# Mask table transferred amid the first projection weights, its copies ahead of the first softmax, and weight magnitudes summed by a ones matmul

## Chip, cores and metric

The kernel runs on one Trainium2 chip, on 8 of its cores. Each core computes 8 of the 64 images and holds all weights; no data pass between cores. The metric is the device time of the slowest core in microseconds (us).

## What is computed

A small vision transformer. Each 96x96 image becomes 36 patches and one class token (37 tokens of width 192). Then come four residual blocks: an attention of 12 heads of 64, a feed-forward block whose weights and activations are quantised, a rotary attention with erf weights, and a block of attention and mixture of experts. Cut to what matters here:

```python
embeds = einsum('bsp,pd->bsd', patches, W) + b + pos
h = h + attn(_layernorm(h))          # scores masked: causal
def weight_quant(w):
    scale = 1.0 / maximum(mean(abs(w)), EPS_Q)
    return clip(round(w * scale), -1, 1) / scale
h = h + ffn(_layernorm(h))           # bitlinear with weight_quant(w_in), weight_quant(w_out)
```

The change touches two things of this: how the mask of the first attention reaches its place, and how the sums behind the two means of `abs(w)` are formed over the 128 partitions. The result is the same.

## The kernel before

A core's 8 images are taken as 4 tiles (i = 0 to 3) of two images, 74 rows each; tiles 0, 1 and 2, 3 form two halves. Each engine runs a program of its own, and semaphores tie them. Outside the start, the order on each engine is written out by hand in the table `ORDER`: a token `name.tiles` calls a step for each of these tiles. So what stands behind a waiting step on its engine waits too.

The start, in the terms that the prediction uses:

- SyncE (SP) issues most transfers in one queue, in order: the patches `xp` in three pieces, the identity `ident`, the mask table `mask_in` (71 rows of 592 floats, L325), then the weights `w1` of the first attention in five column groups (L328, L329). Each group comes as a piece of 128 rows and one of 64 rows. In the profile `w1` is called `w`. ScalarE issues the patch weights `wtok` in three pieces (L838); semaphore `x2` stands for the third pieces of `xp` and `wtok` together.
- GpSimd (POOL) clears and fills small tiles, issues the DMAs of the position table, the biases `bqk` and `bv_t` (L364, L365), clears the unused parts of `w1` and `w3` (L367, L368, which the first projection waits for as `zeros`), sets the ones column of `V` (L370), and then computes 1/sqrt(variance) of each tile (`root_var`, L376 and L378).
- TensorE (PE) embeds the patches (L507), transposes the normalised rows (L517), and then forms queries and keys (`queries_keys0`, L527 and L528) of one half from the first four groups of `w1`: for each of the groups it waits for that group. Scores (L574 adds the mask, L578 the products) follow, then values (L531, L532; `values0`, fifth group), the transposes of the probabilities (L597), the weighted sum (`weighted0`, L608).
- VectorE (DVE) begins with a wait for `ident` and `mask_in` together (semaphore `fixed`), copies the mask into `query_rows` and `key_cols` (L1104, L1106) and the identity into bf16 (L1107), forms `posb` (L1109), and only then adds it to the embedded rows (L1143), takes the statistics (L1114, L1116) and normalises (L1120). `keys_out0` moves the keys out of PSUM (L1156), `softmax_in` (L1165, L1171) prepares the softmax.
- The sum of magnitudes: ScalarE (ACT) takes the absolute values of `win_in` and `wout_in` with a running sum for each partition (`wsum`, L852). POOL adds these over the partitions (`partition_all_reduce`, L407) behind the bias of the first half's residual (L402). DVE makes mean and reciprocal of it (L1180 to L1184), ACT scales the weights (`quant_scaled`, L858, 128x2048 and 128x768), DVE rounds them (L1189, L1193) for the feed-forward block.

## Time and profile before

| what | us |
|---|---|
| median of 3 runs | 266.73 (266.63, 266.73, 268.65) |
| the profiled execution, as the runs are timed | 265.15 |
| its span on the slowest core (core 2), first to last instruction | 263.4 |
| spans of the eight cores | 261.0 to 263.4 |
| PE busy in the span | 224.8 (85%) |
| DVE, ACT, POOL busy | 156.3, 126.1, 115.3 |

The span is what the trace covers; the 1.8 us beside it lie before the first and behind the last instruction. Times in the trace count from the span's start. The rows below name a line, an engine, the operation, the tile written and the tiles read; in square brackets stands how long the engine had been idle and what ended that ("issue": nothing that the profile shows). "PEclk" is the clock granted to PE as a share of 2.4 GHz: 0.50 is the lower of its two levels.

### The profile page before, as it was taken

To read this page: it belongs to the slowest core of one execution; us is meant where nothing else is said; L and a number is where in the kernel's file an instruction comes from. 1 tells how busy PE (TensorE), PEld (TensorE's weight loads), DVE (VectorE), ACT (ScalarE), POOL (GpSimd) and SP (SyncE) were. 2 spreads that over 40 slices of the span, in tenths; PEclk is the share of its full clock that TensorE was granted. 3 is DMA by queue.
4 is the path that set the end of the run, shared out by engine and by line. 5 is a ranking of instruction groups with operands and counts; after the bars stand their busy time and mean duration, and the time that the engine had idled before them with its cause. 6 is when DMAs were issued, how large, how long until landed. Compare 5 with 4: busy or idle time off the path is not lost.

```text
span 263.4 us, 4546 instructions; the slowest of 8 cores (261.0 to 263.4 us)
## 1 busy us (share of the span) xinstructions
PE 224.8 (85%) x1688; PEld 197.6 (75%) x1688; DVE 156.3 (59%) x369; ACT 126.1 (48%) x279; POOL 115.3 (44%) x157
## 2 busy tenths in 40 slices
PE   0951989999995659898889999975989999999994
PEld 0841956849971359696778999955979999999993
DVE  0006342119978855763961374477379999998574
ACT  1000135776159641913015595212787887785551
POOL 8302505106168631390531054124399888984000
PEclk9996899999998558999757997565699999999999
DMA  6999799300000000005000000600005533500001
GB/s 146 212 232 311 209 207 322 125 0 2 4 2 0 0 0 2 1 0 208 4 0 0 2 2 0 212 1 0 0 4 209 209 114 106 203 1 1 2 0 35
DMA packets 6677, 20.35 MB, mean 77 GB/s; under 512 B 1320, under 2 KB 3048, under 8 KB 6336
## 3 DMA queue, kind: packets, MB, share of 16 engines
q1 hardware_dynamic: 5840, 18.64, 22.3%
q0 software_dynamic: 384, 0.84, 1.9%
q10 hardware_dynamic: 432, 0.59, 0.9%
q8 instruction: 13, 0.21, 0.4%
q14 instruction: 8, 0.07, 0.1%
HBM read 19.84 MB, written 0.23 MB: 76 GB/s over the span
## 4 chain that ended last, share of the span: by engine, by line
PE 68%; DVE 12%; DMA 7%; ACT 5%; issue 4%; POOL 2%; SPq 1%; DVEq 0%; POOLq 0%; ACTq 0%
PE ps L778 13%; DMA mask_in<-in_masks_dram 7%; PE ps L676 6%; PE ps L527 6%; PE ps L528 5%; PE ps L787 3%; PE ps L792 2%; PE ps L608 2%; PE ps L789 2%; PE ps L788 2%; PE ps L791 2%; PE ps L737 2%; PE ps L713 2%; PE ps L624 2%; PE ps L691 2%
## 5 line engine op out<-in xcount | busy, mean ns | idle before, releaser
L1418 DVE TENSOR_TENSOR gl<-graw,gh 128x296 fp32r<-128x296 f32 x48 | 40.8, 851 | 7.0 <-ACT gh L1075 6.0
L448 POOL TENSOR_TENSOR e1l<-est,e1h 128x768 fp32r<-128x768 f32 x16 | 30.4, 1922 | 24.8 <-ACT e1h L981 24.8
L778 PE MATMUL ps<-xT,e1h 128*128 128x296 f32 x144 | 36.1, 315 | 0.0
L778 PE MATMUL ps<-xT,e1l 128*128 128x296 f32 x96 | 28.8, 310 | 0.0
L527 PE MATMUL ps<-xf,w 128*128 128x148 f32 x108 | 26.7, 334 | 2.1 <-ACT xf L842 1.8
L1069 ACT ACTIVATE graw<-ps 128x296 f32<-128x296 f32 x48 | 20.1, 419 | 17.4 <-PE ps L778 17.2
L376 POOL TENSOR_TENSOR vare<-mv,eps_ln 74x1 f32<-74x1 f32 x24 | 5.5, 229 | 50.9 <-DVE mv L1116 50.7
L778 PEld LDWEIGHTS ps<-xT,e1h 128*128 128x128 f32 x144 | 26.1, 200 | 0.2 <-issue 0.2
L528 PE MATMUL ps<-xf,w 128*128 128x148 f32 x108 | 25.5, 323 | 0.0
L1411 DVE TENSOR_TENSOR graw<-graw,ps 128x296 f32<-128x296 f32 x48 | 21.6, 452 | 2.3 <-PE ps L804 2.3
L527 PEld LDWEIGHTS ps<-xf,w 128*128 128x128 f32 x108 | 20.3, 225 | 3.0 <-ACT xf L842 2.7
L1075 ACT CAST gh<-graw 128x296 fp32r<-128x296 f32 x48 | 20.9, 435 | 2.8 <-DVE graw L1411 1.9
L1165 DVE TENSOR_REDUCE peak<-ps 74x12 f32<-74x888 f32 x8 | 8.6, 1075 | 19.9 <-PE ps L737 10.9
L528 PEld LDWEIGHTS ps<-xf,w 128*128 128x128 f32 x108 | 20.3, 223 | 0.0
L778 PEld LDWEIGHTS ps<-xT,e1l 128*128 128x128 f32 x96 | 19.3, 201 | 0.0
L676 PEld LDWEIGHTS ps<-V,Pt 74*74 74x74 f32 x192 | 17.6, 184 | 2.0 <-DVE Pt L1309 1.9
L676 PE MATMUL ps<-V,Pt 74*74 74x17 f32 x192 | 17.8, 243 | 1.5 <-DVE Pt L1309 1.5
L517 PE MATMUL ps<-ident,y 74*128 74x74 f32 x32 | 5.6, 288 | 15.6 <-DVE y L1120 11.2
L454 POOL TENSOR_TENSOR e<-est,e 128x384 fp32r<-128x384 f32 x16 | 17.4, 1089 | 0.0
L517 PEld LDWEIGHTS ps<-ident,y 74*128 74x128 f32 x32 | 4.2, 177 | 17.4 <-issue 7.8
L787 PE MATMUL ps<-gh,e 128*128 128x296 f32 x48 | 15.4, 322 | 1.2 <-DVE gl L1418 1.2
L507 PE MATMUL ps<-wtok,xp 128*74 128x192 f32 x48 | 10.7, 398 | 6.2 <-DMA xp<-in_x_dram 6.2
(192 smaller groups left out, 545.3 us busy)
## 6 DMA issues: line engine op xcount, KB each, us to landing
est<-in_moe_dram SPq DMA_DIRECT2D x8, 768.0 KB, 5.7
est<-in_moe_dram SPq DMA_DIRECT2D x8, 576.0 KB, 6.7
w<-in_w_dram SPq DMA_DIRECT2D x1, 1152.0 KB, 11.7
win_in<-in_win_dram SPq DMA_DIRECT2D x1, 1024.0 KB, 8.3
w<-in_w_dram SPq DMA_DIRECT2D x5, 192.0 KB, 7.0
xp<-in_x_dram SPq DMA_DIRECT2D x3, 296.0 KB, 5.7
wtok<-in_wtok_dram ACTq DMA_DIRECT2D x3, 192.0 KB, 6.8
wo<-in_wo_dram SPq DMA_DIRECT2D x1, 576.0 KB, 13.7
```

Source lines behind the costliest of these rows:

```text
L448: nc.gpsimd.tensor_tensor(e1l[:, c, :], raw, e1h[:, c, :].bitcast(F32), ALU.subtract).then_inc(W["el"], 1)
L454: nc.gpsimd.tensor_tensor(e2[:, k, D + K1:2 * D], raw[:, :, 0:K0], e2[:, k, 0:K0].bitcast(F32), ALU.subtract).then_inc(W["el"], 1)
L507: mm = nc.tensor.matmul(ps[0:R, 2 * i, 0:D], xp[:, k, cols(i)], wtok[:, k, :], start=(k == 0), stop=(k == NK - 1))
L527: nc.tensor.matmul(ps[:, bank, a:a + HALF], w[:, 0, c:c + 128], xf[:, 0, at], start=True, stop=False)
L528: return nc.tensor.matmul(ps[:, bank, a:a + HALF], w[:, 1, c:c + 128], xf[:, 1, at], start=False, stop=True)
L676: mm = nc.tensor.matmul(ps[0:R, 2 * i, n * (HE + 1):(n + 1) * (HE + 1)], Pt1[:, i, n * R:(n + 1) * R], V1[:, i, n, :], start=True, stop=True)
L778: mm = nc.tensor.matmul(ps[:, j % 4, 0:N], wt, xT[:, k, :], start=(n == 0), stop=(n == 4))
L787: nc.tensor.matmul(ps[:, 4, 0:N], w2[:, k, 0:K0], high, start=first, stop=False)
L1069: nc.scalar.activation(graw[:, j % RING, :], ps[:, j % 4, 0:N], ACT.Gelu).then_inc(X["gelu"], 1)
L1075: nc.scalar.copy(gh[:, j % 3, :], graw[:, j % RING, :]).then_inc(X["gh"], 1)
L1411: nc.vector.tensor_tensor(graw[:, j % RING, :], graw[:, j % RING, :], ps[:, 6 + j // FM % 2, 0:N], ALU.mult).then_inc(X["gate"], 1)
L1418: nc.vector.tensor_tensor(gl[:, j % 3, :], graw[:, j % RING, :], gh[:, j % 3, :].bitcast(F32), ALU.subtract).then_inc(X["gl"], 1)
```

## The change

Four edits go together.

1. The mask table is issued behind the first two groups of `w1` instead of ahead of them, with a semaphore of its own; `ident` gets its own too.
2. DVE no longer starts with the three copies. They form a step `masks.0` between the keys of the first half and the first softmax.
3. POOL fills a tile `ones` (128x128), and waits for `x2` ahead of the DMA of `bv_t`. This wait stands ahead of all that POOL does next: the clearing of `w1` and `w3`, the ones of `V`, and `root_var`.
4. The partition sum on POOL goes. PE multiplies `ones` with `wsum` in a step `quant.0` between the transposes of tile 1 and the values of tile 2; it writes two spare columns of PSUM bank 0, so it waits until ACT has taken the transposed probabilities of tile 0 out of this bank (`pt` 2). DVE reads the sums from PSUM. On ACT `quant_scaled` moves from ahead of the values of tiles 2 and 3 (`scores0.2`) to behind them, and `weighted0` waits for the reciprocal.

```diff
 ORDER "tensor":
-        qk0.1 scores0.01 turn0.0 qk0.3 turn0.1 scores0.23 weight0.01 ...
+        qk0.1 scores0.01 turn0.0 qk0.3 turn0.1 quant.0 scores0.23 weight0.01 ...
 ORDER "vector":
-        qk0_out.1 softmax0.01 qk0_out.3 turn0.1 softmax0.23 ...
+        qk0_out.1 masks.0 softmax0.01 qk0_out.3 turn0.1 softmax0.23 ...
 ORDER "scalar":
-        ... turn0_out.01 weight0.1 scores0.2 exp0.23 ...
+        ... turn0_out.01 scores0.2 weight0.1 exp0.23 ...
@@ sync
-            sp.dma_start(ident[:, :], t["ident"]).then_inc(IN["fixed"], 16)
-            sp.dma_start(mask_in[:, :], t["masks"]).then_inc(IN["fixed"], 16)
+            sp.dma_start(ident[:, :], t["ident"]).then_inc(IN["ident"], 16)
             for c in range(5):
...
+                if c == 1:
+                    sp.dma_start(mask_in[:, :], t["masks"]).then_inc(IN["masks"], 16)
@@ gpsimd
+            nc.gpsimd.memset(ones[:, :], 1.0).then_inc(C["ones"], 1)
             nc.gpsimd.dma_start(bqk[:, :], t["b_qk"]).then_inc(IN["bias"], 16)
+            pool.wait_ge(IN["x2"], 32)
             nc.gpsimd.dma_start(bv_t[:, :], t["b_v"].to_broadcast([R, NH * HD])).then_inc(IN["bias"], 16)
...
-            def quant_sum():
-                pool.wait_ge(Q["sum"], 2)
-                nc.gpsimd.partition_all_reduce(wall[:, :], wsum[:, :], 128, RADD).then_inc(Q["all"], 1)
@@ tensor
+            def quant_total(_):
+                pe.wait_ge(Q["sum"], 2)
+                pe.wait_ge(C["ones"], 1)
+                pe.wait_ge(A0["pt"], 2)
+                nc.tensor.matmul(ps[:, 0, 508:510], ones[:, :], wsum[:, :], start=True, stop=True).then_inc(Q["all"], 1)
...
+                    pe.wait_ge(Q["rec"], 2)
@@ vector
-            dve.wait_ge(IN["fixed"], 32)
-            nc.vector.tensor_copy(query_rows ...)
-            nc.vector.tensor_copy(key_cols ...)
-            nc.vector.tensor_copy(identb[:, :], ident[:, :]).then_inc(C["identb"], 1)
...
+            def masks_in(_):
+                dve.wait_ge(IN["masks"], 16)
...
-                    nc.vector.tensor_scalar(wmean[:, n:n + 1], wall[:, n:n + 1], 1.0 / size, 1e-5, ALU.mult, ALU.max
+                    nc.vector.tensor_scalar(wmean[:, n:n + 1], ps[:, 0, 508 + n:509 + n], 1.0 / size, 1e-5, ALU.mult, ALU.max
```

The order on DVE at the program's start. `in_fixed` is the landing of identity and masks, `in_pos` that of the position table, `embed_done` counts embedded tiles. Before:

```order
L1104 CAST query_rows<-mask_in 71x148 [waits in_fixed]
L1106 CAST key_cols<-mask_in 71x444
L1107 CAST identb<-ident 128x128
L1109 TENSOR_TENSOR posb<-posb,bo_t 74x192 [waits in_pos]
L1143 TENSOR_TENSOR h<-ps,posb 74x192 [waits embed_done,const_posb]
```

And now:

```order
L1108 TENSOR_TENSOR posb<-posb,bo_t 74x192 [waits in_pos]
L1142 TENSOR_TENSOR h<-ps,posb 74x192 [waits embed_done,const_posb]
L1113 BN_STATS stats<-h 74x6 [waits vector_own]
L1115 BN_AGGR mv<-stats 74x2 [waits vector_own]
```

The three copies now stand behind the two moves of the keys, ahead of the first softmax.

The order on POOL from the bias DMAs to the first variance. `ISA` is an instruction without tiles that the compiler puts there. Before:

```order
L365 DMA bv_t<-in_b_v_dram 74x768
L367 MEMSET w_131 64x2304
L368 MEMSET w_121 64x2304
L370 MEMSET V 74x48
L376 ISA
L376 TENSOR_TENSOR vare<-mv,eps_ln 74x1 [waits ln_0_mv,const_fill]
```

And now:

```order
L368 DMA bv_t<-in_b_v_dram 74x768 [waits in_x2]
L370 MEMSET w_131 64x2304
L371 MEMSET w_121 64x2304
L373 MEMSET V 74x48
L379 ISA
L379 TENSOR_TENSOR vare<-mv,eps_ln 74x1 [waits ln_0_mv,const_fill]
```

Nothing has changed places in this piece; the wait for `x2` at its head is new, and the `ISA` row ahead of the first variance is still there. Further on, POOL had this around the partition sum:

```order
L402 TENSOR_TENSOR h<-h,bo_t 74x384 [waits ln_1_y,const_bo1]
L407 ISA
L407 ISA wall<-wsum 128x2 [waits quant_sum]
L402 ISA
L402 TENSOR_TENSOR h<-h,bo_t 74x384 [waits ln_3_y]
```

All three `ISA` rows of this piece are gone now.

The order on PE behind the queries and keys of the second half. Now:

```order
L600 MATMUL ps<-ident,prob 74x74 [waits attn0_exp]
L600 MATMUL ps<-ident,prob 74x74 x5
L593 MATMUL ps<-wsum,ones 128x2 [waits attn0_pt,const_ones,quant_sum]
L528 MATMUL ps<-w_131,xf 74x384 [waits attn0_ko,attn0_qo,in_w1_4]
```

Before, the values (L531 then, L528 now) followed on the transposes (L597 then, L600 now) directly; the row of L593 is new between them.

## Rows read from the trace of the kernel before

**Rows 1.** Chain of waits in order of time: start, us, what.

```profile
2.75 18.15 DMA mask_in<-in_masks_dram
...
46.65 5.74 issue
```

**Rows 2.** Timeline, 3 to 27 us: start us, us, engine, line, what.

```profile
3.96 0.53 POOL L365 DMA_DIRECT2D bv_t<-in_b_v_dram  x1
...
8.39 0.20 POOL L370 MEMSET V<- 74x48 f32 x1
...
21.89 0.35 DVE L1143 TENSOR_TENSOR h<-ps,posb 74x192 f32<-74x192 f32 x1
...
23.00 0.19 POOL L376 TENSOR_TENSOR vare<-mv,eps_ln 74x1 f32<-74x1 f32 x1 [14.41 <-DVE mv L1116]
...
26.01 0.86 PE L527 MATMUL ps<-xf,w 128*128 128x148 f32 x2 [0.37 <-ACT xf L842]
```

**Rows 3.** Timeline of POOL around the partition sum.

```profile
45.64 1.00 POOL L402 TENSOR_TENSOR h<-h,bo_t 74x384 f32<-74x384 f32 x1
52.39 0.41 POOL L407 PARTITION_ALL_REDUCE wall<-wsum  x1 [5.75 <-issue]
59.74 1.00 POOL L402 TENSOR_TENSOR h<-h,bo_t 74x384 f32<-74x384 f32 x1 [6.95 <-issue]
```

**Rows 4.** Line 507, 15 to 16.9 us: duration ns min/median/max, first and last start us.

```profile
L507 PE MATMUL ps<-wtok,xp x12: 326/326/326, 14.8 to 16.6; 128*74 128x192 f32 x12
```

**Rows 5.** Issues of the patch weights on ACT, and tile wtok's landings.

```profile
0.74 1.37 ACTq L838 DMA_DIRECT2D wtok<-in_wtok_dram  x3
...
DMA to landing us min/median/max: 3.7/6.8/10.8
```

**Rows 6.** SP's issues of the first and fourth 64-row piece of w1 (timeline).

```profile
4.76 2.51 SPq L329 DMA_DIRECT2D w<-in_w_dram  x1
...
13.77 0.47 SPq L329 DMA_DIRECT2D w<-in_w_dram  x1
```

**Rows 7.** DMA view of the same two: size, us from issue to landing.

```profile
w<-in_w_dram SPq DMA_DIRECT2D x1, 96.0 KB, 17.0
...
w<-in_w_dram SPq DMA_DIRECT2D x1, 96.0 KB, 10.6
```

**Rows 8.** Windows: start:end, length, busy of PE, PEld, DVE, ACT, POOL, PEclk, DMA share, GB/s.

```profile
17.00:23.00 6.00, 0.00 (x0) 0.00 (x0) 1.98 (x8) 0.00 (x0) 0.00 (x0) 0.91 0.94 268
26.00:28.00 2.00, 1.99 (x8) 1.99 (x9) 1.39 (x5) 0.00 (x0) 1.77 (x5) 0.50 0.35 107
46.70:52.30 5.60, 5.30 (x44) 4.68 (x43) 0.62 (x1) 3.65 (x11) 0.00 (x0) 1.00 0.27 107
53.00:59.50 6.50, 6.04 (x48) 3.04 (x48) 1.00 (x4) 4.39 (x4) 0.00 (x0) 1.00 0.00 0
```

**Rows 9.** Line 528, first half of queries and keys, then second half.

```profile
L528 PE MATMUL ps<-xf,w x24: 289/289/454, 26.7 to 33.4; 128*128 128x148 f32 x24
...
L528 PE MATMUL ps<-xf,w x24: 289/289/289, 44.3 to 50.0; 128*128 128x148 f32 x24
```

**Rows 10.** Timeline of DVE: the second move of the keys, first half.

```profile
32.20 0.62 DVE L1156 TENSOR_TENSOR KT<-ps,bqk 128x444 f32<-128x444 f32 x1 [2.33 <-PE ps L528]
```

**Rows 11.** Timeline of PE and ACT, 51 to 61 us.

```profile
51.15 1.80 ACT L890 COPY Pt<-ps 74x444 f32<-74x444 f32 x4
51.37 0.84 PE L531 MATMUL ps<-w,xf 128*74 128x384 f32 x2 [0.30 <-issue]
...
53.34 2.09 ACT L858 ACTIVATE win_in<-win_in,magic,wrec 128x2048 f32<-128x2048 f32 x1 [0.39 <-DVE w L1184]
...
56.27 1.47 ACT L878 COPY V<-ps 74x768 f32<-74x768 f32 x2
57.18 0.59 PE L574 MATMUL ps<-key_cols,query_rows 71*74 71x444 f32 x2 [0.46 <-ACT V L878]
...
60.54 1.10 ACT L885 ACTIVATE prob<-prob 74x444 f32<-74x444 f32 x2 [2.80 <-DVE prob L1171]
```

More of the change, by code:

```diff
@@ L11 @@
 AX = mybir.AxisListType
-RADD = bass.bass_isa.ReduceOp.add
 CORES = 8
@@ L52 @@
     "tensor": """
-        qk0.1 scores0.01 turn0.0 qk0.3 turn0.1 scores0.23 weight0.01 turn0.23 oturn0.0 weight0.2 oproj0.0 oturn0.1
+        qk0.1 scores0.01 turn0.0 qk0.3 turn0.1 quant.0 scores0.23 weight0.01 turn0.23 oturn0.0 weight0.2 oproj0.0 oturn0.1
         weight0.3 oproj0.1 oturn0.23 oproj0.2 rturn.0 oproj0.3 up.0 rturn.1 up.1 rturn.2 up.2 rturn.3 up.3 hturn.01
@@ L61 @@
     "vector": """
-        qk0_out.1 softmax0.01 qk0_out.3 turn0.1 softmax0.23 norm0.01 oturn0.1 norm0.2 res0.0 norm0.3 rows.0 res0.1
+        qk0_out.1 masks.0 softmax0.01 qk0_out.3 turn0.1 softmax0.23 norm0.01 oturn0.1 norm0.2 res0.0 norm0.3 rows.0 res0.1
         root1.0 scale1.0 rows.1 int1.0 res0.2 root1.1 scale1.1 rows.2 res0.3 root1.2 int1.1 scale1.2 rows.3 gated.0
@@ L69 @@
     "scalar": """
-        qk0_out.1 exp0.0 scores0.1 exp0.1 qk0_out.3 turn0_out.01 weight0.1 scores0.2 exp0.23 turn0_out.23
+        qk0_out.1 exp0.0 scores0.1 exp0.1 qk0_out.3 turn0_out.01 scores0.2 weight0.1 exp0.23 turn0_out.23
         oturn0_out.01 rows.0 oturn0_out.23 round1.0 rows.1 rturn_out.0 round1.1 rows.2 gate_act.0 rturn_out.1 rows.3
@@ L158, in build_program @@
         g_out = put(fix, "g_out", [R, HF], F32)
-        wsum, wall, wmean, wrec, w127 = (put(fix, n, [128, 2], F32) for n in ("wsum", "wall", "wmean", "wrec", "w127"))
+        wsum, wmean, wrec, w127 = (put(fix, n, [128, 2], F32) for n in ("wsum", "wmean", "wrec", "w127"))
+        ones = put(fix, "ones", [128, 128], F32)
         ss, rq, rms, amax, amaxc, arec, qscale, dscale = (
@@ L271, in build_program @@
         IN = {n: sem(f"in_{n}") for n in
-              "x0 x1 x2 fixed pos bias gain quant wo1 w3 rope router out".split()}
+              "x0 x1 x2 ident masks pos bias gain quant wo1 w3 rope router out".split()}
         w1_in = [sem(f"in_w1_{c}") for c in range(5)]
         e_in = [sem(f"in_e{e}") for e in range(2)]
-        C = signals("const", "fill zeros posb masks identb bo1")
+        C = signals("const", "fill ones zeros posb masks identb bo1")
         W = signals("weights", "eh el")
@@ L518, in turn_rows @@
                 tr.then_inc(COLS[i // 2]["tr"], 1)
-            pe.wait_ge(IN["fixed"], 32)
+            pe.wait_ge(IN["ident"], 16)
             for i in range(2):
@@ L753, in router_logits @@
                 mm.then_inc(RT["logits"], 1)
-            in_turn(ORDER["tensor"], {"qk0": odd(queries_keys0), "scores0": scores_values0, "turn0": of_layer(turned, A0, prob),
+            in_turn(ORDER["tensor"], {"quant": quant_total, "qk0": odd(queries_keys0), "scores0": scores_values0, "turn0": of_layer(turned, A0, prob),
                      "weight0": weighted0, "oturn0": outputs_turned0, "oproj0": outputs0,
@@ L1102, in _ @@
         def _(dve):
-            dve.wait_ge(IN["fixed"], 32)
-            nc.vector.tensor_copy(query_rows[:, :, :], mask_in[:, 0:2 * R].rearrange("p (a r) -> p a r", a=2)
-                                  ).then_inc(C["masks"], 1)
-            nc.vector.tensor_copy(key_cols[:, :], mask_in[:, 2 * R:2 * R + HR]).then_inc(C["masks"], 1)
-            nc.vector.tensor_copy(identb[:, :], ident[:, :]).then_inc(C["identb"], 1)
             dve.wait_ge(IN["pos"], 16 * (IPT + 1))
@@ L1159, in keys_out0 @@
                                             ).then_inc(A0["ko"], 1)
+            def masks_in(_):
+                dve.wait_ge(IN["masks"], 16)
+                nc.vector.tensor_copy(query_rows[:, :, :], mask_in[:, 0:2 * R].rearrange("p (a r) -> p a r", a=2)
+                                      ).then_inc(C["masks"], 1)
+                nc.vector.tensor_copy(key_cols[:, :], mask_in[:, 2 * R:2 * R + HR]).then_inc(C["masks"], 1)
+                dve.wait_ge(IN["ident"], 16)
+                nc.vector.tensor_copy(identb[:, :], ident[:, :]).then_inc(C["identb"], 1)
             def softmax_in(A, dst, i):
@@ L1353, in _ @@
             least = 1e-6
-            in_turn(ORDER["vector"], {"qk0_out": odd(keys_out0), "softmax0": of_layer(softmax_in, A0, prob), "turn0": at_turn0, "oturn0": at_oturn0,
+            in_turn(ORDER["vector"], {"masks": masks_in, "qk0_out": odd(keys_out0), "softmax0": of_layer(softmax_in, A0, prob), "turn0": at_turn0, "oturn0": at_oturn0,
                      "norm0": normalise0, "res0": residual0,
```

2 lines of the change are left out of this document (removed).

## Prediction, made before the changed kernel ran

> **What bounds the kernel now.** I read the chain of waits first, because it says what must move for the end to move. It begins with the transfer of the mask, issued at 2.75 us and 18.15 us under way [rows 1]: until 20.90 us everything else is waited out. The timeline of the start then shows who waits. VectorE's first sum of embedded rows starts at 21.89 [rows 2], right behind the mask's copies, while TensorE's last embedding matmul starts at 16.6 [rows 4], spaced (16.6 - 14.8) / 11 = 0.16 us; tile 0, whose last matmul is the one ahead of these twelve, is done at about 14.8 - 0.16 + 0.33 = 15.0. So VectorE could start 6.9 us sooner. From there to the first query/key matmul one reads: variance on GpSimd at 23.00, TensorE at 26.01, 3.01 us later [rows 2]. The distance from VectorE's first sum to the variance is 1.11 us.
>
> The second place where the chain does no work is 5.74 us from 46.65 [rows 1]. The timeline of GpSimd says what it is: its residual bias ends at 46.64, the partition sum starts 5.75 us later at 52.39, and after it ends at 52.80 GpSimd does nothing for another 6.95 us, though the bias it does at 59.74 needs nothing that was late [rows 3]. In the order an `ISA` instruction stands in each of these two gaps. I take such a one to cost about 6 to 7 us of GpSimd. A third one stands ahead of the first variance; before the change it lay within an idle time of 14.41 us [rows 2] and cost nothing that could be seen.
>
> **The start.** The edit removes VectorE's wait for the mask. By VectorE alone the gain would be 6.9 us. But GpSimd now waits for `x2` ahead of the bias DMA, and everything behind it there is late: two clearings, the ones of `V`, the `ISA`, the variances. I price that queue.
>
> - `x2`: the third piece of `wtok` is issued by about 1.66 us (three in 1.37 us from 0.74) and the longest landing is 10.8 us [rows 5]: 12.4. The 222 KB of `bv_t` no longer compete; at 268 GB/s [rows 8] they are worth at most 0.8 us, and I take half: 12.0.
> - From the issue of `bv_t` to the end of `V`'s ones: 3.96 to 8.59 [rows 2], 4.63 us. GpSimd is then at 16.6.
> - The `ISA`. The nearest rows are the gaps of 5.75 and 6.95 us [rows 3]. The second leads back to the arithmetic that the first variance needs too, so I take 6.95. From below it could be nothing, should what is wanted be there already; from above only the idle time of 14.41 us bounds it, since it fitted in there. Variance at 16.6 + 6.95 = 23.6, against 23.00 [rows 2]: **+0.6 us**, where the plain reading of the change says -6.
>
> The Trainium skill, GPSIMD Engine Reference, section Instruction dispatch, speaks of just this: the first call to a freshly loaded GpSimd routine pays about 6 us for the code load, with nothing visible in the profile. The two gaps of 5.75 and 6.95 us agree. An estimate by the page's 5.95 us instead of 6.95 would put the variance at 22.6, 0.4 sooner than before.
>
> Behind the variance nothing changes: transposes, copies and the first query/key matmul follow 3.0 us later, at 26.6. The 64-row piece of the first group landed at 4.76 + 17.0 = 21.8 with the mask ahead, and that of the fourth at 13.77 + 10.6 = 24.4 [rows 6, 7]; with the mask later none comes later, so at 26.6 all four groups are there. `zeros` is done before 16.6. The mask now has two groups ahead of it in SP's queue instead of behind it; mask and both groups together were in before the fourth group, by 24.4, and should be so again. Its copies stand behind the keys' second move at 32.20 [rows 10], so they wait for nothing, and they are done before the scores begin. The four gain and bias DMAs that GpSimd issues behind the variances start about when they did.
>
> TensorE's clock: granted 0.50, its lower level (1.2 of 2.4 GHz), from 26 to 28 us, after it had been idle since 16.9 [rows 8, 4]. The first half's matmuls of L528 take 33.4 - 26.7 = 6.7 us, the second half's at full clock 50.0 - 44.3 = 5.7 [rows 9]. In the forecast the idle time stays, so the low clock does too; no change, give or take 1.0 us.
>
> **The sum of magnitudes.** The way over GpSimd kept ScalarE's scaling from starting until 53.34, and the values' copies stood behind it, at 56.27; TensorE's scores waited 0.46 us for them, until 57.18 [rows 11]. Removing the partition sum can give back this 0.46 us and no more, for TensorE itself was busy until 56.72. Against it stands TensorE's new step. It waits for both copies of tile 0's probabilities: four copies in 1.80 us from 51.15, so two are out at 52.05 [rows 11]. TensorE had started its values at 51.37 [rows 11], and all of them are queued behind the new step, as are scores, weighted sums and the rest. The step is one 128x2 matmul with a weight load and a semaphore at each side; the nearest row is the 0.33 us of an embedding matmul [rows 4]. The values start at 52.05 + 0.1 + 0.3 = 52.45, 1.1 us late. They end at 57.8 instead of 56.72, and the scores follow at once, for their copy is no longer behind the scaling: 57.8 against 57.18 is **+0.6 us**. Bounds: -0.46 if the wait is over when TensorE comes, +1.1 if the released wait returns elsewhere.
>
> The scaling on ScalarE now stands behind the values' copies. The last values end at 57.8, their copy 0.75 us later [rows 11], and the scaling takes 56.27 - 53.34 = 2.9 us [rows 11]: until 61.5. The exponentials behind it became ready at 60.54 [rows 11] + 0.6 = 61.1; 0.4 us of delay, covered by TensorE's weighted sums of tiles 0 and 1, queued between scores and transposes. If that cover went, it would be 0.4. GpSimd is freed of some 13 us of gaps, but its value biases came in time before, so that is worth nothing.
>
> **The sum.** +0.6 + 0.6 = +1.2 us. The profiled execution has 265.15 us (span 263.4 and 1.8 around it), so 266.4 by it. It lies 1.6 us under the median of 266.73; measured as the median is, I forecast **267.9 us**. The own range of this case: `x2` sooner by 0.4 and a gap of 5.75 give -1.0; the `ISA` at 8.2, one 1.2 us step (the spread of the two gaps) above, gives 269.1, and the clock 1.0 more: 266 to 270.
>
> **Rivals.**
>
> *The code is there already.* If the `ISA` ahead of the first variance costs nothing, since the same routine was last in use, GpSimd is ready at 16.6, the variance runs 6.4 us sooner and queries and keys could start at 19.6. For it: no row shows the time of this one. Against it: the one at 52.80 took the full 6.95 us. TensorE would then be held by the fourth group of `w1`, 24.4 [rows 6, 7]: the DMA pieces behind the mask gain nothing. The last L528 starts at 24.4 + 1.3 = 25.7 against 33.4, -7.7, which holds the gain of the full clock too; +0.6 for the sum of magnitudes and 0.3 for the bias DMAs that now run beside these pieces: -6.8, 259.9 us.
>
> *The load is drawn out by the transfers (slower).* The gap of 5.75 us had a mean DMA share of 0.27 beside it, the one of 6.95 none, but from 17 to 23 us the share is 0.94 [rows 8]. If GpSimd's code comes over the same memory, the third may take longer. For it: the high share. Against it: the gap with DMA traffic is the shorter one. Priced at a third longer, 9.3 us: variance at 16.6 + 9.3 = 25.9, +2.9, and +0.6 for the sum of magnitudes: 270.2 us. It decides from 8.4 us on: the start is then 2.1 us late, and with the 0.6 the loss reaches 1%.
>
> *A mild gain.* If the step `quant.0` costs nothing and the 0.46 us are won, and the start has a gap of 5.75 and `x2` at 11.6 (variance at 11.6 + 4.63 + 5.75 = 22.0, so -1.0): 266.73 - 1.0 - 0.46 = 265.3 us. For it: `x2` has less beside it. Against it: four favourable ends at once.
>
> *The mask stays slow.* If it needs its 18.15 us from its new issue at about 10.9, it lands at 29.0, still ahead of 32.20 [rows 10]: hidden in the forecast case. Only beside a free `ISA` would it count; the fourth group behind it would then hold TensorE to about 31, and the time is near 266.
>
> The Trainium skill, DMA: Bandwidth & Descriptors, section Why a DMA increments its semaphore by 16 and not by 1, says that a transfer is split over the largest number of engines up to 16 that divides its rows, which is one engine for 71 rows. Mask and 64-row pieces agree: 18.15 and 17.0 us [rows 1, 7]. By this rule moving the mask speeds up the groups now ahead of it and leaves the fourth at 24.4; without the rule the free-`ISA` case would come out nearer 258.
>
> **Chances.** Forecast 0.52; code there already 0.17; load drawn out 0.22; the mild gain 0.06; mask slow 0.03. About 1% of 266.73, 2.7 us, is what a measurement of this kernel can tell from no change. Faster by over 1%: the free `ISA` and a little of the mild gain, 0.19. Slower by over 1%: most of the drawn-out load and a few of a hundred of the forecast, 0.24. Within: 0.57. The range that holds the time 8 times in 10 must take in much of both sides: 259.8 to 270.8 us.
>
> **What would show it.** Right: GpSimd's first variance (now L379) at 23 to 24.5 us with some 7 us of idle time behind the ones of `V` at 16.6; VectorE's first sum at 15; TensorE's first L524 at 26 to 27.5 at clock 0.50; the step L593 at 51.5 to 53.5, with TensorE idle about 1 us ahead of it; no wait for `mask_in`. Wrong: a variance before 20 us (the code was there), or after 26 (drawn out); a start of the values within 0.3 us of the transposes' end; a wait of the scores for the mask's copies.

## The result, and the profile after

The changed kernel takes 262.17 us (median of four runs, 262.03 to 262.82), the kernel before beside it 266.68 (264.69 to 268.65): a ratio of 0.9881, with a 95% interval of 0.9851 to 0.9911. It is 1.2% faster; the forecast was 267.9 us and no change. Some executions of any of these kernels are several per cent longer, at a lower granted clock on some cores; ratios and their intervals leave such executions out, medians and ranges take in all.

The page of the changed kernel is of core 6. Its summary of the chain, then two of its pieces in order of time (start us, us, what). The mask, which began the chain before [rows 1], is gone from it; a 64-row piece of `w1` stands there.

```profile
PE 72%; DVE 11%; DMA 7%; ACT 3%; SPq 2%; issue 2%; POOL 1%; DVEq 0%; ACTq 0%; POOLq 0%
...
6.12 1.50 SPq L327
7.66 18.73 DMA w<-in_w_dram
```

The timeline of core 2, the core of [rows 2], at the start (start us, us, engine, line, what, and in brackets the idle time ahead and its releaser), GpSimd's rows first, then VectorE's:

```profile
11.88 0.53 POOL L368 DMA_DIRECT2D bv_t<-in_b_v_dram  x1 [7.92 <-DMA wtok<-in_wtok_dram]
...
16.31 0.20 POOL L373 MEMSET V<- 74x48 f32 x1
16.50 0.20 POOL L379 TENSOR_TENSOR vare<-mv,eps_ln 74x1 f32<-74x1 f32 x1
...
15.15 0.35 DVE L1142 TENSOR_TENSOR h<-ps,posb 74x192 f32<-74x192 f32 x1 [2.20 <-PE ps L504]
...
28.29 0.22 DVE L1162 CAST query_rows<-mask_in 71x148 fp32r<-71x148 f32 x1
```

GpSimd's wait for `x2` and VectorE's first sum are where the prediction had them (12.0 and 15.0). But the first variance follows the ones of `V` at once, on all eight cores. The 6.95 us priced between them aren't there: 16.50 against the forecast's 23.6 and 23.00 before [rows 2]. The mask's copies wait for nothing.

TensorE of core 6 shows what bounds the start instead:

```profile
19.46 0.52 PE L524 MATMUL ps<-xf,w 128*128 128x148 f32 x2 [0.37 <-ACT xf L846]
...
20.71 0.70 PE L524 MATMUL ps<-xf,w 128*128 128x148 f32 x2
...
24.00 0.41 PE L525 MATMUL ps<-xf,w 128*128 128x148 f32 x2
26.43 0.52 PE L524 MATMUL ps<-xf,w 128*128 128x148 f32 x2 [2.02 <-DMA w<-in_w_dram]
...
32.42 0.63 PE L571 MATMUL ps<-key_cols,query_rows 71*74 71x444 f32 x2 [0.77 <-ACT QT L872]
```

The third group of query/key matmuls waits for its piece of `w1`: 2.02 us here, 0.41 to 2.44 on all eight cores. The pairs that take 0.70 us instead of 0.41 are at the lower clock. Windows of the same core (columns as [rows 8]) show it: the mean granted clock is 0.57 and 0.54 on either side of the wait.

```profile
20.00:24.00 4.00, 4.00 (x20) 4.00 (x20) 1.73 (x5) 0.00 (x0) 3.27 (x7) 0.57 0.99 319
24.00:27.00 3.00, 0.98 (x8) 0.76 (x7) 0.00 (x0) 0.93 (x3) 0.00 (x0) 1.00 1.11 242
27.00:30.00 3.00, 3.00 (x15) 3.00 (x14) 0.94 (x3) 0.00 (x0) 0.00 (x0) 0.54 0.59 157
```

Behind the transposes, TensorE and ScalarE on core 2 (to be read against [rows 11]):

```profile
47.33 1.80 ACT L894 COPY Pt<-ps 74x444 f32<-74x444 f32 x4
48.42 0.35 PE L593 MATMUL ps<-wsum,ones 128*128 128x2 f32 x2 [1.17 <-ACT Pt L894]
48.64 0.85 PE L528 MATMUL ps<-w,xf 128*74 128x384 f32 x2
...
53.54 0.87 PE L571 MATMUL ps<-key_cols,query_rows 71*74 71x444 f32 x2
...
54.73 2.10 ACT L862 ACTIVATE win_in<-win_in,magic,wrec 128x2048 f32<-128x2048 f32 x1
...
56.81 1.41 PE L612 MATMUL ps<-V,Pt 74*74 74x65 f32 x18
```

The new step waits 1.17 us for the copies, and the scores follow the values without the 0.46 us of before.

Where the time went, by the first scores and the first weighted sums of tile 0, read on each core: the scores come at 27.6 to 32.4 us (mean 29.8) against 33.5 to 35.1 (34.4), so -4.6; from there to the weighted sums it takes 25.93 on every core against 25.3 to 26.2 (25.49), so +0.44; from there to the feed-forward block's first matmuls (with `wq_in`) it takes 18.1 in both. Together -4.2. The spans of the eight cores in these two executions fall by 3.5 by the mean (262.2 to 258.7), so 0.7 us are lost again further on, and the cause of that is open; the medians of the times fall by 4.5.

### The profile page after: what moved, and what is told of

The parts are those of the page before. It is cut to its first block, busy times and chain, and to the rows that moved or that the text cites. A ratio compares the mean times of both kernels' runs of the same rounds, so it can differ in the third digit from the quotient of the medians.

```text
span 260.4 us, 4548 instructions; the slowest of 8 cores (256.8 to 260.4 us)
## 1 busy us (share of the span) xinstructions
PE 223.9 (86%) x1690; PEld 197.6 (76%) x1690; DVE 155.1 (60%) x369; ACT 125.9 (48%) x279; POOL 114.3 (44%) x157
## 4 chain that ended last, share of the span: by engine, by line
PE 72%; DVE 11%; DMA 7%; ACT 3%; SPq 2%; issue 2%; POOL 1%; DVEq 0%; ACTq 0%; POOLq 0%
PE ps L782 13%; DMA w<-in_w_dram 7%; PE ps L524 6%; PE ps L680 6%; PE ps L525 5%; PE ps L791 3%; PE ps L528 3%; PE ps L529 3%; PE ps L796 3%; PE ps L792 3%; PE ps L795 3%; PE ps L793 3%; PE ps L612 3%; PE ps L741 2%; PE ps L717 2%; PE ps L600 2%
## 5 line engine op out<-in xcount | busy, mean ns | idle before, releaser
L1425 DVE TENSOR_TENSOR gl<-graw,gh 128x296 fp32r<-128x296 f32 x48 | 39.4, 821 | 9.6 <-ACT gh L1079 8.6
L447 POOL TENSOR_TENSOR e1l<-est,e1h 128x768 fp32r<-128x768 f32 x16 | 30.2, 1907 | 24.0 <-ACT e1h L985 23.9
L782 PE MATMUL ps<-xT,e1h 128*128 128x296 f32 x144 | 36.5, 318 | 0.0
L524 PE MATMUL ps<-xf,w 128*128 128x148 f32 x108 | 26.2, 328 | 4.2 <-DMA w<-in_w_dram 2.0
L1073 ACT ACTIVATE graw<-ps 128x296 f32<-128x296 f32 x48 | 20.1, 419 | 18.8 <-PE ps L782 18.7
L782 PEld LDWEIGHTS ps<-xT,e1h 128*128 128x128 f32 x144 | 26.7, 205 | 0.2 <-issue 0.2
L525 PE MATMUL ps<-xf,w 128*128 128x148 f32 x108 | 25.6, 324 | 0.0
L524 PEld LDWEIGHTS ps<-xf,w 128*128 128x128 f32 x108 | 20.0, 221 | 5.2 <-ACT xf L846 2.6
L1079 ACT CAST gh<-graw 128x296 fp32r<-128x296 f32 x48 | 20.9, 435 | 3.0 <-DVE graw L1418 2.1
L525 PEld LDWEIGHTS ps<-xf,w 128*128 128x128 f32 x108 | 20.0, 220 | 0.0
L397 POOL TENSOR_TENSOR V<-V,bv_t 74x768 f32<-74x768 f32 x4 | 6.7, 1679 | 26.1 <-ACT V L882 26.1
L504 PE MATMUL ps<-wtok,xp 128*74 128x192 f32 x48 | 9.9, 376 | 6.4 <-DMA xp<-in_x_dram 6.4
L796 PE MATMUL ps<-gl,e 128*128 128x296 f32 x48 | 14.6, 304 | 0.0
## 6 DMA issues: line engine op xcount, KB each, us to landing
w<-in_w_dram SPq DMA_DIRECT2D x1, 1152.0 KB, 10.4
```

The costliest lines, as they stand in the source:

```text
L447: nc.gpsimd.tensor_tensor(e1l[:, c, :], raw, e1h[:, c, :].bitcast(F32), ALU.subtract).then_inc(W["el"], 1)
L524: nc.tensor.matmul(ps[:, bank, a:a + HALF], w[:, 0, c:c + 128], xf[:, 0, at], start=True, stop=False)
L525: return nc.tensor.matmul(ps[:, bank, a:a + HALF], w[:, 1, c:c + 128], xf[:, 1, at], start=False, stop=True)
L782: mm = nc.tensor.matmul(ps[:, j % 4, 0:N], wt, xT[:, k, :], start=(n == 0), stop=(n == 4))
L796: mm = nc.tensor.matmul(ps[:, 5, 0:N], w2[:, k, K0:D + K1], low, start=False, stop=last)
L1073: nc.scalar.activation(graw[:, j % RING, :], ps[:, j % 4, 0:N], ACT.Gelu).then_inc(X["gelu"], 1)
```

## The experiments

Each kernel ran beside the kernel before on one chip, in five batches; ratios are to the kernel before of the same batch. Runs of different batches are compared by these ratios or by their traces. In the first batch (e1 to e4) the kernel before itself spread from 264.5 to 288.9 us, so those four are read by their traces, and two of them were run again. "Scores" are the first scores of tile 0 by core, "gap" is GpSimd's idle time ahead of the partition sum.

| run | what | median (range), us | ratio [interval] | scores (mean) |
|---|---|---|---|---|
| e1 | masks only | 275.6 (274.6 to 278.0) | | 27.6 to 35.5 (30.3) |
| e2 | no wait for `x2` | 264.7 (262.8 to 279.0) | | 27.8 to 32.3 (29.8) |
| e3 | partition sum kept | 274.6 (268.7 to 277.8) | | 28.0 to 31.4 (29.2) |
| e4 | second partition sum, early | 273.1 (272.8 to 273.6) | | 40.4 to 43.7 (41.8) |
| e5 | mask in 64 + 7 rows | 261.1 (259.6 to 263.0) | 0.982 [0.977, 0.987] | 25.0 to 31.5 (28.3) |
| e6 | mask behind all of `w1` | 267.0 (265.4 to 268.5) | 1.004 [1.001, 1.007] | 27.8 to 33.7 (30.3) |
| e9 | e5, no `x2` wait, other bank | 257.1 (256.4 to 259.7) | 0.967 [0.962, 0.973] | 23.6 to 27.6 (25.4) |
| e10 | changed kernel again | 262.0 (261.1 to 265.9) | 0.984 [0.980, 0.987] | 27.5 to 31.9 (29.4) |
| e7 | ones matmul in another bank | 261.0 (259.4 to 262.1) | 0.978 [0.973, 0.984] | 27.3 to 32.7 (29.3) |
| e12 | before + ones matmul | 266.6 (265.6 to 292.0) | 1.001 [0.998, 1.004] | 33.0 to 35.2 (34.1) |
| e8 | before + mask in 64 + 7 | 262.7 (261.0 to 267.3) | 0.982 [0.976, 0.988] | 24.2 to 31.6 (27.3) |
| e11 | e3, expert weights held | 270.5 (269.1 to 271.8) | 1.015 [1.010, 1.020] | 27.0 to 31.1 (29.0) |
| e13 | partition sum left behind | 272.5 (272.0 to 273.4) | 1.024 [1.022, 1.027] | 39.7 to 41.6 (40.4) |
| e14 | arithmetic left behind | 262.4 (261.5 to 263.0) | 0.985 [0.982, 0.988] | 27.7 to 32.3 (29.5) |
| e15 | e5, partition sum kept | 261.1 (261.0 to 270.3) | 0.981 [0.979, 0.983] | 25.5 to 31.5 (28.5) |
| e16 | before, split, other bank | 261.0 (260.4 to 261.3) | 0.981 [0.979, 0.983] | 24.9 to 31.9 (28.0) |
| e17 | e3 again | 276.3 (272.3 to 277.2) | 1.024 [1.018, 1.031] | 27.6 to 33.1 (29.2) |
| e18 | e2 again | 266.8 (261.0 to 269.4) | 0.986 [0.977, 0.995] | 27.6 to 34.0 (30.6) |

**Is the switch of routine free, and why?** e4 puts a partition sum ahead of the wait; e13 and e14 leave one behind at the end, e14 with an addition after it.

```diff
+            pool.wait_ge(C["ones"], 1)                                          # e4, ahead of pool.wait_ge(IN["x2"], 32)
+            nc.gpsimd.partition_all_reduce(spare[:, :], ones[:, 0:2], 128, RADD)
...
+            nc.gpsimd.partition_all_reduce(spare[:, :], ones[:, 0:2], 128, RADD).then_inc(C["last"], 1)   # e13, e14, last
+            pool.wait_ge(C["last"], 1)                                          # e14 only
+            nc.gpsimd.tensor_tensor(spare[:, :], spare[:, :], ones[:, 0:2], ALU.add).then_inc(C["last"], 1)
```

> The changed kernel plus one partition sum on GpSimd (two columns of the ones tile into a spare tile) behind the filling of ones and ahead of the wait for x2. It makes GpSimd hold the other routine when it comes to the ISA ahead of the first variance. Theory R: the partition sum starts about 5.7 us after its ISA, so GpSimd comes to its wait for x2 at about 10 us, in time; then the ISA costs its 6.95 us, the first variance is at 23 to 24.5 us, and the time about 267 to 269. Rival T (a load goes on beside the waits and fillings ahead of it): first variance at 15 to 17.3, time about 262.

> The changed kernel with a partition sum of the ones as the very last instruction of GpSimd, behind the last expert weights (about 237 us, where GpSimd has nothing more to do); its result is used by nothing. The routine that an execution leaves behind in GpSimd is then the partition sum's, not the arithmetic's. Theory L (the first variance is free of a load because the previous execution left its routine in place): the first variance comes 7 to 12 us behind the ones of V, at 22 to 30 us instead of 14.5 to 17.5, with that idle time on GpSimd; first scores at 34 to 42 us; the time 268 to 275 us. Rival P (each execution finds the arithmetic routine in place, whatever ran last): variance and scores as in the changed kernel, the time 262 to 263 us.

> As the run with the partition sum last, and behind it one addition on GpSimd, so that the arithmetic routine is loaded again before the end. It has both loads at the end (237 to 251 us, beside TensorE's last stage) and leaves the arithmetic routine behind. Theory L and rival P both say: variance at 14.5 to 18 us and the time of the changed kernel, 262 give or take 1. Were it slow too, the loads at the end would be what costs, not what is left behind.

In e4 the early sum starts only 10.2 to 13.6 us after its wait, and the variance another 7 to 10 us behind the ones of `V`. The time is above what was expected, because both loads were longer than the 5.7 and 6.95 us taken for them. The timeline of GpSimd in e13, core 2, and then in e14, same core:

```profile
15.78 0.20 POOL L375 MEMSET V<- 74x48 f32 x1
29.00 0.18 POOL L381 TENSOR_TENSOR vare<-mv,eps_ln 74x1 f32<-74x1 f32 x1 [13.01 <-issue]
```

```profile
15.96 0.20 POOL L375 MEMSET V<- 74x48 f32 x1
16.40 0.20 POOL L381 TENSOR_TENSOR vare<-mv,eps_ln 74x1 f32<-74x1 f32 x1 [0.24 <-issue]
...
238.35 0.41 POOL L498 PARTITION_ALL_REDUCE spare<-ones  x1 [6.35 <-issue]
245.91 0.18 POOL L500 TENSOR_TENSOR spare<-spare,ones 128x2 f32<-128x2 f32 x1 [7.15 <-issue]
```

Instruction for instruction, the start of the two is the same; only what the previous execution left in GpSimd differs. That is shown as the cause: 8.7 to 13.2 us of idle time on the eight cores against 0.24, and 272.5 against 262.4 us. The loads at the end of e14 cost nothing.

**The partition sum.** e3 and e17 undo edit 4 (the ones matmul and ScalarE's order) alone; e1 has edits 1 and 2 alone (no `x2` wait, partition sum kept); e12 has edit 4 alone.

```diff
-                pe.wait_ge(A0["pt"], 2)                                         # e1, e3, e17
-                nc.tensor.matmul(ps[:, 0, 508:510], ones[:, :], wsum[:, :], start=True, stop=True).then_inc(Q["all"], 1)
+                pool.wait_ge(Q["sum"], 2)
+                nc.gpsimd.partition_all_reduce(wall[:, :], wsum[:, :], 128, RADD).then_inc(Q["all"], 1)
```

> The change without its wait for x2 and with the partition sum kept on GpSimd: edits 1 and 2 alone. Theory A (the whole gain is the start; the sum of magnitudes costs TensorE 0.5 us): first variance near 16 us (VectorE's statistics at 15.2 set it), query/key matmuls from about 19, the wait for the third and fourth weight group as in the changed kernel (to 25 to 28 us), and the time 0.3 to 1 us below the changed kernel's 262.2. Rival B (the sum on TensorE is what pays, since it frees GpSimd of two gaps of 6 to 7 us): about 265, at least 2 us above the changed kernel.

> The changed kernel with the partition sum back on GpSimd (edit 4 undone), the wait for x2 kept. Theory R (the ISA ahead of the first variance is free because the routine that the last execution left is the one wanted): first variance at 15 to 17.3 us, as in the changed kernel, though this program switches routines later. Rival S (it is free only in a program that never switches): first variance at 22 to 24 us and the time at 266 or more. The time by theory R: 261.5 to 262.2, as the partition sum cost 0.5 us less on TensorE's path.

> Run e3 (the changed kernel with the partition sum kept) once more, since the kernel before itself spread from 264.5 to 288.9 us beside the first one. If the collision of the routine's load with the transfers is real: gaps ahead of the sum of 6.5 to 11.5 us, stretches at the lower clock between 50 and 72 us on two or more cores, and 268 us or more, 1% and more above the kernel before. If it was that batch alone: 261 to 264 us, as with the split mask (261.1).

> The kernel before with only the ones matmul in place of the partition sum; the mask first and VectorE's wait for it stay, GpSimd's wait for x2 isn't there. Theory I (interaction: the partition sum costs about nothing in the kernel before, and only a start that is sooner brings its code load amid the weights' transfers): scores of tile 0 at 33.5 to 35 us as before, from there to the weighted sums of tile 0 25.9 us against 25.2 to 26.2 before, the time within 1 us of the kernel before's. Rival (the ones matmul is worth something by itself): 2 us or more under the kernel before's.

In e3 the variance stood 0.24 us behind the ones of `V`, although the partition sum was still in the program: taking the sum out is not what makes the switch free. The kernel before ends with arithmetic as well, so its switch was most likely free too, though no row of it can show that. But the sum itself was late, and so the time was 274.6 us and not the 261.5 to 262.2 expected. Timeline of core 1 in e17, then its windows:

```profile
39.28 0.99 POOL L406 TENSOR_TENSOR h<-h,bo_t 74x384 f32<-74x384 f32 x1
...
51.09 0.40 POOL L411 PARTITION_ALL_REDUCE wall<-wsum  x1 [10.81 <-issue]
...
52.04 2.09 ACT L868 ACTIVATE win_in<-win_in,magic,wrec 128x2048 f32<-128x2048 f32 x1 [5.46 <-DVE w L1197]
...
54.96 1.47 ACT L888 COPY V<-ps 74x768 f32<-74x768 f32 x2
55.88 0.99 PE L578 MATMUL ps<-key_cols,query_rows 71*74 71x444 f32 x2 [5.53 <-ACT V L888]
...
58.42 0.99 POOL L406 TENSOR_TENSOR h<-h,bo_t 74x384 f32<-74x384 f32 x1 [6.93 <-issue]
```

```profile
52.00:58.00 6.00, 2.12 (x20) 1.53 (x22) 0.01 (x1) 4.38 (x4) 0.00 (x0) 0.72 0.00 0
58.00:64.00 6.00, 6.00 (x58) 5.11 (x57) 4.44 (x6) 2.02 (x4) 4.25 (x3) 0.50 0.01 3
64.00:70.00 6.00, 6.00 (x50) 6.00 (x50) 3.57 (x6) 1.38 (x4) 0.00 (x0) 0.50 0.00 0
```

This is a chain of four: the sum starts after 10.81 us of idle time though `wsum` is ready, ScalarE's scaling behind it, the values' copies behind that, and TensorE stands 5.53 us. Then its clock is 0.50 for 23.9 us, and what takes 18.1 us from the weighted sums on takes 26.4. In e17 the gap is 6.7 to 11.9 us by core and six cores have such a low stretch, of 17 to 24 us; in e3 it is 6.5 to 11.5 us, and the execution in its trace (268.7 us) has one such stretch of 17 us. How long the stand is does not tell how long the stretch will be: core 1 of e3 stands 6.21 us and has 6.8 us at the lower clock, core 5 of e17 stands 2.01 us and has 17. The first expectation for e1 had not seen this coming; e17 met the one that had. e12 is the other half: alone, the ones matmul is worth nothing (25.93 us from scores to weighted sums on all cores, as in the changed kernel).

**What makes the load long.** e11 is e3 with the expert weights held; e8 and e15 cross mask and sum.

```diff
+            sp.wait_ge(Q["all"], 1)                                             # e11, ahead of the loop over experts
             for e in range(E):
```

> The changed kernel with the partition sum on GpSimd kept (run as e3 before), and the transfers of the expert weights held until that sum is done; the expert weights are wanted only past 170 us. Theory M (the load of the sum's code is drawn out by the transfers beside it, to 6.5 to 11.5 us, and that is what made e3 slow): the gap ahead of the sum is 5.5 to 6.2 us on every core, from the scores of tile 0 to those of tile 2 it is 22.2 to 23.5 us, no stretch at the lower clock between 53 and 72 us, and the time is 260 to 263 us. Rival (the sum is slow for another cause, its place right behind the residual bias or the chain by itself): the gap stays 6.5 to 11.5 us and the time 268 to 276.

> The kernel before with the mask brought by two transfers, of 64 and 7 rows, still ahead of w1; nothing else. If one engine carries the 71 rows, the mask now lands at 8 to 14 us instead of 20, VectorE's first sum starts at 15, the first variance at 14.5 to 17 and the scores of tile 0 at 25 to 30 us, 5 to 8 us sooner. Theory I: the partition sum's code load then falls into the transfers of the expert weights, takes 6.5 to 11 us instead of 5.5 to 6.5, and TensorE waits and falls to its lower clock on some cores, so that the time is 262 to 274 us: most of the gain is gone again. Rival: the gain carries through, 258.5 to 261 us.

> The changed kernel with the partition sum kept (as run e3) and the mask in 64 and 7 rows. Run e3 had gaps of 6.5 to 11.5 us ahead of the sum and 268.7 to 277.8 us; the kernel before with only the mask split had 5.6 to 6.1 us on seven cores and 8.1 on one, and 262.7 us, though the DMA share in that gap was 0.89 to 1.00. Theory D (the one-engine mask keeps SP's queue back, so that the expert weights are issued at 34 to 40 us, right ahead of the load of the routine; with the mask split they are issued by 34 and the load comes behind them): gaps of 5.6 to 6.5 us on most cores, low clock between 50 and 72 us on at most one core, the time 260 to 264 us. Rival E (the mask's new place or GpSimd's wait makes the difference): gaps of 6.5 to 11.5 us, 268 us and more.

Core 0 of e11, GpSimd:

```profile
45.08 0.41 POOL L412 PARTITION_ALL_REDUCE wall<-wsum  x1 [5.46 <-issue]
55.04 1.00 POOL L407 TENSOR_TENSOR h<-h,bo_t 74x384 f32<-74x384 f32 x1 [9.56 <-issue]
```

With a DMA share of 0.01 to 0.15 in the gap, the load takes 5.46 to 5.81 us on all eight cores. The held transfers then start, and the load of the arithmetic routine, 6.6 to 7.6 us in e3 where the transfers were over, takes 8.1 to 12.5 us beside them (shares 0.67 to 0.87). So these transfers draw out a load that they run beside; that is shown in both directions, for the expert weights. The time did not come down, since the long load had only moved: on three cores TensorE is 6 to 8 us late behind GpSimd's value biases (core 5: a stand of 5.15 us in the weighted sums). The mechanism of the first theory was right, its time (260 to 263 us) wrong.

The cross gives the size of the interaction (medians, us, out of several batches):

| | mask in one transfer | mask in 64 + 7 rows |
|---|---|---|
| mask amid `w1`, ones matmul | 262.0 (e10) | 261.1 (e5) |
| mask amid `w1`, partition sum | 274.6, 276.3 (e3, e17) | 261.1 (e15) |
| mask first, ones matmul | 266.6 (e12) | 261.0 (e16, in the other bank) |
| mask first, partition sum | 266.0 to 267.0 (before, batches 2 to 5) | 262.7 (e8) |

The ones matmul saves 12.6 and 14.3 us by these medians in one of the four cells; by the ratios (e10 0.984, e17 1.024) it is some 11 us. In the other three it saves nothing that the ratios show: 1.001 for e12, 0.982 against 0.981 for e5 and e15 and for e8 and e16, where e16 also has the other bank. In e8 the gap is 5.6 to 6.1 us on seven cores (8.1 on the eighth), in e15 5.8 to 6.6 on all, at shares of 0.81 to 1.00: heavy traffic alone isn't enough to draw a load out, and e8 missed the 6.5 to 11 us expected of it. The split is no full cure: the trace of e15 is of its execution of 270.3 us, in which core 3 has 17 us at the lower clock behind a stand of 1.28 us. Theory D said the issue time of the expert weights decides. In e3 and e17 SP issues the fourth of them at 34.5 to 38.3, in e15 at 29.2 to 36.5; these overlap, so theory D is not shown, and what in the traffic it is stays open.

**The mask's one engine.** e5 and e6:

```diff
-                    sp.dma_start(mask_in[:, :], t["masks"]).then_inc(IN["masks"], 16)
+                    sp.dma_start(mask_in[0:64, :], t["masks"][0:64, :]).then_inc(IN["masks"], 16)      # e5
+                    sp.dma_start(mask_in[64:MK, :], t["masks"][64:MK, :]).then_inc(IN["masks"], 16)
...
-                if c == 1:
+                if c == 4:                                                      # e6
```

> The changed kernel with the mask brought by two transfers, of 64 and of 7 rows, instead of one of 71 rows. In the changed kernel the third and fourth groups of query/key matmuls start at 23.3 to 26.4 and 24.9 to 28.8 us and the first scores at 27.6 to 32.4, though the first group starts at 17.7 to 20.2. Theory U: the one engine that carries the 71 rows holds back that engine's share of the w1 pieces queued behind it. Then the mask lands before 16 us, the third group starts at 20 to 22, the scores of tile 0 at 24.5 to 27.5, and the time is 2 to 4 us under the changed kernel's. Rival V: the 64-row pieces are late by the sum of what is in flight (a DMA share of 0.9 and more), whoever carries the mask. Then the mask lands sooner, but the third and fourth groups start within 1 us of where they did and the time is within 1 us of the changed kernel's.

> The changed kernel with the mask issued behind all five pieces of w1 instead of behind the second. Theory U (the mask's one engine holds back the w1 pieces behind it): the third and fourth groups start at 20 to 23 us, 2 to 4 us sooner; the mask lands at 26 to 33 us, near the keys' second move, so its copies become the last thing ahead of the first softmax; the scores of tile 0 start 1 to 3 us sooner, the time is 0 to 3 us under the changed kernel's. Rival V (sum of the traffic): the third and fourth groups start within 1 us of where they did, and the time is within 1 us or above by what the mask is late.

In e5 no core waits for a third or fourth group any more, and none does in the other runs with the mask split (e8, e9, e15, e16); the third starts at 20.8 to 27.3 us against 23.2 to 25.9 in e10. Core 3 of e5:

```profile
17.68 0.52 PE L525 MATMUL ps<-xf,w 128*128 128x148 f32 x2 [0.37 <-ACT xf L847]
...
25.01 0.62 PE L572 MATMUL ps<-key_cols,query_rows 71*74 71x444 f32 x2 [0.76 <-ACT QT L873]
```

That is theory U's cause, but not its gain: by the mean the scores are 1.0 us sooner than in e10 and the time 0.9, where 2 to 4 were expected, and the intervals don't part the two. On every core the variance stands at once behind the ones of `V`, as in the changed kernel, at 14.8 to 18.5 us, so GpSimd's wait for `x2` is next, and on five cores TensorE's clock is low for 3.4 to 6.8 us in these matmuls. e6 moves the groups sooner too (third at 20.6 to 23.9), and the mask becomes the last:

```profile
29.21 0.23 DVE L1162 CAST query_rows<-mask_in 71x148 fp32r<-71x148 f32 x1 [5.80 <-DMA mask_in<-in_masks_dram]
...
29.89 0.99 PE L571 MATMUL ps<-key_cols,query_rows 71*74 71x444 f32 x2 [5.37 <-DVE key_cols L1164]
```

This is core 3, with the mask issued at 10.5: 18.7 us under way, as before. The 5.37 us stand comes with 6.8 us at the lower clock; six cores have 6.8 to 10.2 us of it from 27 us on, and the mean of all eight from scores to weighted sums is 27.98 us where e10 has 25.92. Theory U was right on the groups and wrong on the time: not 0 to 3 us under the changed kernel's, but 5.0 above, and all of the gain is gone.

**GpSimd's wait, the other bank, and all together.** e2 and e18 drop `pool.wait_ge(IN["x2"], 32)`. e7 has

```diff
-                pe.wait_ge(A0["pt"], 2)
-                nc.tensor.matmul(ps[:, 0, 508:510], ones[:, :], wsum[:, :], start=True, stop=True).then_inc(Q["all"], 1)
+                pe.wait_ge(A0["qo"], 12)
+                pe.wait_ge(A0["ko"], 4)
+                nc.tensor.matmul(ps[:, 7, 508:510], ones[:, :], wsum[:, :], start=True, stop=True).then_inc(Q["all"], 1)
```

with VectorE reading the sums there and TensorE's wait for the reciprocal moved ahead of the values of tile 3. e9 joins both with e5's split; e16 has the split ahead of `w1`, the other bank and no wait.

> The changed kernel without GpSimd's wait for x2, so that bv_t is issued at about 4 us. The first variance should start at 15.3 to 16.2 instead of 15 to 17. If the start is bound by the weight groups 3 and 4 of w1 landing at 25 to 28 us (theory A), the time stays within 0.5 us of the changed kernel. If GpSimd's queue behind the wait bounds the start (rival), it falls by 1 us or more.

> Run e2 (the changed kernel without GpSimd's wait for x2) once more, for the same reason; there it had 262.8 to 279.0 us and its first scores at 27.8 to 32.3 us, as in the changed kernel. If the wait costs nothing as long as the mask is on one engine: 261 to 263 us, scores at 27.5 to 32.5 us. If the wait is worth what it is with the split mask (first scores 2 us sooner by the mean of the cores): 259 to 260.5 us.

> The changed kernel with one edit: the ones matmul writes into a bank that the queries and keys have left, and waits for their copies instead of for the copies of tile 0's and 1's probabilities; the start is the changed kernel's. In the changed kernel TensorE stands 1.2 us in that wait, and 22.67 us lie between the scores of tile 0 and those of tile 2. Theory W (the wait for the copies is on the path): 21.9 to 22.0 us there, and the time 0.7 us under the changed kernel's, about 261.3. Rival: what is gained is given back at the next wait, and weighted sums and time stay where they are, within 0.3 us.

> The changed kernel with three edits: GpSimd doesn't wait for x2 ahead of the value bias; the mask in 64 and 7 rows; the ones matmul writes into a bank that the queries and keys have left, so that it waits for their copies and not for the copies of the probabilities. By theory U and by 'the ones matmul's wait for the probabilities costs 0.8 us': first scores at 24 to 27 us, the step from there to the scores of tile 2 22.0 us against 22.7 in the changed kernel, the time 257 to 260 us. Rival: the start is bound by the traffic; the time is 261 to 262.5, a gain of the other bank alone. Below both would be a start that is 4 us sooner, 256.

> The kernel before with the mask in 64 and 7 rows, still ahead of w1 and copied at the start, and with the ones matmul in the free bank; no wait for x2. Against the run that combined the same with the mask amid w1 (257.1 us) it tells what the mask's new place is worth once it is split. If nothing: 256.5 to 257.7 us, first scores at 23.5 to 28 us. If the two small transfers ahead of x and w1 still hold VectorE: first scores 1 to 2 us later and the time 258 to 260 us, as the kernel before with the split mask had its scores at 24.2 to 31.6 us.

> The changed kernel itself once more, beside the three others on one chip, so that small differences can be read. All theories: 262.2 give or take 1 us, 1 to 1.5% under the kernel before; the first scores at 27.6 to 32.4 us by core.

Without the wait, the first query/key matmuls come at 17.5 (e2) instead of 18.9 by the mean, and the scores no sooner (29.8 in both; 30.6 in e18): the third group is waited for anyway, on all eight cores of both. The times of e2 and e18 spread too far to tell a gain from a loss: 264.7 and 266.8 us lie above both ranges expected, and e18's ratio, 0.986, is the changed kernel's. With the mask split the same edit counts: e9's scores are 2.9 us sooner than e5's by the mean, only one core of eight has a low stretch there (five in e5), and with e7's 0.71 us (21.96 from scores to scores against 22.67) that is 3.6 of the 4.0 us between the two times. e7, core 2:

```profile
49.53 0.35 PE L596 MATMUL ps<-wsum,ones 128*128 128x2 f32 x2 [0.45 <-ACT QT L874]
```

e9 is the fastest, 3.3% under the kernel before. e16 tells what the mask's new place is worth once it is split: there VectorE still waits for the mask ahead of everything (13.0 us on core 0, 16.9 on core 5), and the time is 261.0, above both ranges expected for it. Against e9 (0.967 and 0.981, intervals apart) the place amid `w1` is still worth 1.4%.

## Why the prediction was wrong

The range of 259.8 to 270.8 us holds 262.2 only because it took in a rival that had 0.17; the path of the forecast did not occur.

- **The routine switch, priced at 6.95 us: the step that failed.** The forecast had 6.95 us between the ones of `V` and the first variance. There it costs 0.0 to 0.24 us, because the previous execution ended with the arithmetic routine (e13 against e14). Against the forecast this is 7.1 us of the variance. The argument "the one at 52.80 took the full 6.95 us" compared a switch away from another routine with none. The rival *the code is there already* named the cause and had 0.17. The Trainium skill, GPSIMD Engine Reference, section Instruction dispatch, speaks of the first call to a freshly loaded routine, about 6 us; e11's 5.46 to 5.81 us agree, and the word that I passed over is "freshly": here it had been loaded already.
- **The load's price where it is needed** was too low as well. Beside the start's transfers it takes 8.7 to 13.2 us (e13), not 6.95 or the 9.3 of *the load is drawn out*. Where the load is needed there (e13), the time is 272.5 us, above the range.
- **The bound behind it**, in the rival that came true: last query/key matmuls 7.7 us sooner, 259.9 us. Measured, the last ones (L525 now, L528 before) start at 26.3 to 31.1 against 32.1 to 33.8 (core 2: 29.6 against 33.4, so 3.8 sooner), and the time is 262.2. I had put the fourth group's landing at 24.4 "with the mask later none comes later"; in the trace the third group starts at 23.3 to 26.4 and the fourth at 24.9 to 28.8, held by the mask's engine (e5), and on five cores a stretch of 3.4 us at the lower clock begins in or behind that wait, where the rival had full clock.
- **The rule on splitting a transfer over engines** (the Trainium skill, DMA: Bandwidth & Descriptors, section Why a DMA increments its semaphore by 16 and not by 1) is borne out beyond the rows it was weighed with: the same mask in 64 and 7 rows is there 10.4 us behind its issue on core 0 of e16 (VectorE's wait for it ends at 12.6 to 16.9 us by core, against 18.7 to 20.9 before), where one transfer of 71 rows took 18.15 and 18.7 us, and alone that edit makes the kernel before 1.8% faster. My use of it stopped at the groups ahead of the mask; those behind it share its engine too.
- **The sum of magnitudes, +0.6**: right in kind and nearly in size. The step waits 1.17 us for the copies (forecast 1.1), the scores' wait of 0.46 is gone, the net is +0.44 by the mean.
- **"This 0.46 us and no more"**, as the worth of removing the partition sum, holds for the kernel before (e12: 1.001) and fails beside the moved mask, where keeping it costs 11 us or more (e17 1.024 against 0.984). No rival had that; it was weighed against rows of the old timing only.
- Mask copies hidden, `x2` at 12.0 (11.88), VectorE's first sum at 15.0 (15.15 on core 2): as predicted. The scaling behind the values' copies shows no cost: from the first weighted sums to the feed-forward block's first matmuls it takes 18.1 us before and after.

## What to carry to other kernels

A GpSimd switch of routine costs only if the other routine is the one last used, and the last execution counts: look at what the program ends with. Weigh each part of a change at the timing that the other parts make, not at that of the kernel before; a slow transfer on one engine holds what is queued behind it as well as its reader, so cut it so that it spreads over the engines, as 64 and 7 rows did here. When a start moves forward, ask which load or transfer now falls beside which other, and whether a stand of a few microseconds will cost TensorE its clock on top.
